# Turned activations stored to DRAM by the mixer and loaded by the 16 shared expert tiles

### What is the reference?

```python
h = _L0_tok_ref(x, scharr)                     # 16 images x 256 rows x 256
h = h + _L0_attn_ref(_layernorm(h), ...)       # mixer
h = h + _L0_ffn_ref(_layernorm(h), ...)        # experts
# _L0_ffn_ref, x_flat = 4096 rows of 256:
shared = silu(x_flat @ shared_w1.T) @ shared_w2.T          # hidden 1024
gate_logits = x_flat @ gate_w.T                            # 8 experts, top 2, softmax
selected = sum over the chosen e of gate_e * (silu(x_flat @ w1_e) @ w2_e)
return shared + selected
```

### What does the change do?

A third DRAM tensor, `x_turned`, holds the turned rows of each image. The mixer stores `xnT` into it; shared tiles load from it, and ScalarE and VectorE make the halves straight out of the loaded tile. The sorted tiles keep the gather from `x_rows` and their transposes.

```diff
+        xtd = nc.dram_tensor("x_turned", (NIMG * P, 2 * W), F32).ap()
 # mixer, SyncE
-                    sp.wait_ge(s_xnout, 16 * 2)
+                    sp.wait_ge(s_xtout, 16 * 2)
                     for r in range(2):
-                        sp.dma_start(m["xt"][r], m["xd"][r * T:(r + 1) * T, :].rearrange("(m p) w -> p m w", p=P)).then_inc(
+                        sp.dma_start(m["xt"][r], m["xtd"][r * P:(r + 1) * P, :].rearrange("p (k t) -> p k t", k=KC)).then_inc(
                             m["s_xtile"][r], 16)
+            def lg(b, p):
+                wait(sp, s_ntc, b + 1)
+                alone(sp)
+                sp.dma_start(m["xtd"][bass.ds(b * P, P), :].rearrange("p (k t) -> p k t", k=KC), m["xnT"]).then_inc(s_xtout, 16)
 # mixer, ScalarE
             def t3(b, p):
                 act.wait_ge(s_nt, b + 1)
                 wait(act, s_lg, b)
+                wait(act, s_xtout, 16 * b)
                 A(m["xnT"], R1[:, :].rearrange("p (k t) -> p k t", k=KC), ACT.Copy).then_inc(s_ntc, 1)
 # experts, SyncE
             def load(i, r, row):
-                wait(sp, s_tx, i - 1)
-                sp.dma_start(xt[r], rows(m["xd"], row)).then_inc(s_x[r], 16)
+                wait(sp, s_xl, i - 1)
+                sp.dma_start(turned(r), m["xtd"][row // 2:row // 2 + P, :].rearrange("p (k t) -> p k t", k=KC)).then_inc(s_x[r], 16)
...
-            sp.wait_ge(s_nout, 32)
+            sp.wait_ge(s_ntc, 1)
+            sp.dma_start(m["xtd"][NTOK // 2 - P:NTOK // 2, :].rearrange("p (k t) -> p k t", k=KC), m["xnT"]).then_inc(s_nout, 16)
+            sp.wait_ge(s_nout, 48)
 # experts, GpSimd: gather(i)
-                wait(pool, s_tx, i - 1)
+                wait(pool, s_xl, i - 1)
 # experts, ScalarE (VectorE's x_lo reads the same src)
-            def x_hi(i, r):
-                wait(act, s_tx, i + 1)
-                A(xT[r][0], TX[:, :].rearrange("p (k t) -> p k t", k=KC), ACT.Copy, scale=S_FX).then_inc(s_xh, 1)
+            def x_hi(i, r, gathered):
+                if gathered:
+                    wait(act, s_tx, i - (S1 - 1))
+                    src = TX[:, :].rearrange("p (k t) -> p k t", k=KC)
+                else:
+                    x_ready(act, i, r)
+                    src = turned(r)
+                wait(act, s_l1, 4 * i - 4)
+                A(xT[r][0], src, ACT.Copy, scale=S_FX).then_inc(s_xh, 1)
 # experts, TensorE
             def shared(i, r):
                 l1(i, r, 0)
-                if not isinstance(i, int) or i + 1 < n_all:
-                    tx(i + 1, 1 - r)
                 l2(i - 1, 1 - r, 0)
...
-            tx(0, 0)
             l1(0, 0, 0, range(0, 2))
...
-            tx(1, 1)
...
-            tx(2, 0)
...
-            tx(S2, S2 % 2)
             l2(S2 - 2, S2 % 2, unit_of(S2 - 2))
             l1(S2, S2 % 2, 0)
-            tx(S2 + 1, (S2 + 1) % 2)
```

More of the change, by code:

```diff
@@ L108, in build @@
         m = dict(
-            h_dram=h_dram, xd=xd, sd=sd, slot_init=slot_init, ident=ident, logits=logits, tok_no=tok_no, slots=slots,
+            h_dram=h_dram, xd=xd, xtd=xtd, sd=sd, slot_init=slot_init, ident=ident, logits=logits, tok_no=tok_no, slots=slots,
             pairs=pairs, tile_expert=tile_expert, iota_e=iota_e, tri=tri, ones=ones, ff=ff, psum=psum, rest=rest)
@@ L343, in mixer_block @@
         s_prev, s_wst, s_lo = sem("xprev_in"), sem("weights_in"), m["s_lo"]
-        s_hout, s_xnout = sem("h_stored"), sem("xn_stored")
+        s_hout, s_xnout, s_xtout = sem("h_stored"), sem("xn_stored"), sem("xnT_stored")
         s_xfill = sem("spare_rows_filled")
@@ L476, in _ @@
             sp.dma_start(m["sd"].rearrange("(p j) c -> p (j c)", p=P), m["slot_init"]).then_inc(s_xfill, 16)
-            program(sp, dict(split=grey, w=w, px=px, t3=t3))
+            program(sp, dict(split=grey, w=w, px=px, t3=t3, lg=lg))
             sp.wait_ge(s_hout, 16 * (NIMG - 1))
             sp.wait_ge(s_xnout, 16 * (NIMG - 1))
+            sp.wait_ge(s_xtout, 16 * (NIMG - 1))
             sp.wait_ge(s_xfill, 16 * 5)
@@ L1237, in expert_block @@
         xt = m["xt"]
+        turned = lambda r: xt[r].rearrange("p m w -> p (m w)").rearrange("p (k t) -> p k t", k=KC)
         xT = [[a.take(KC * T, F16).rearrange("p (k t) -> p k t", k=KC) for _ in range(2)] for _ in range(2)]
@@ L1260, in alone, with x_ready @@
             eng.sem_inc(s_on, 1)
+        def x_ready(eng, i, r):
+            if isinstance(i, int) and i >= S2:
+                wait(eng, s_x[r], 16 * len([k for k in (*range(S1), *range(S2, i + 1)) if k % 2 == r]))
+            else:
+                wait(eng, s_x[r], 8 * uses(i, r))
         def uses(i, r):
@@ L1372, in _ @@
                                     ALU.pow).then_inc(s_nrs, 1)
-            pool.wait_ge(s_nout, 32)
+            pool.wait_ge(s_nout, 48)
             pool.wait_ge(s_slots, 1)
@@ L1410, in h_hi, with tile @@
                   scale=S_FH).then_inc(s_hh, 1)
-            def step(i, r):
+            def tile(i, r, gathered):
                 for n in range(4):
@@ L1416, in step, with in_front_of_shared, in_front_of_sorted @@
                 if not isinstance(i, int) or i + 1 < n_all:
-                    x_hi(i + 1, 1 - r)
+                    x_hi(i + 1, 1 - r, gathered)
+            def in_front_of_shared(i, r):
+                tile(i, r, False)
+            def in_front_of_sorted(i, r):
+                tile(i, r, True)
             def splitting(i, r):
-                step(i, r)
+                tile(i, r, False)
                 for q in range(2):
@@ L1424, in splitting @@
                     A(ff[0][:, bass.ds(k * n_w + late0, n_w)], stage[q], ACT.Copy, scale=S_FW).then_inc(s_wh, 1)
-            x_hi(0, 0)
+            x_hi(0, 0, False)
             for n in range(4):
@@ L1432, in _ @@
                     A(m["xnT"], PRE[:, :].rearrange("p (k t) -> p k t", k=KC), ACT.Copy).then_inc(s_ntc, 1)
-            x_hi(1, 1)
+            x_hi(1, 1, False)
             act.wait_ge(s_diff, 1)
@@ L1439, in _ @@
             tiles(act, splitting, 4, n_splitting)
-            tiles(act, step, n_splitting, n_all)
+            tiles(act, in_front_of_shared, n_splitting, S1 - 1)
+            tiles(act, in_front_of_sorted, S1 - 1, S2 - 1)
+            for i in range(S2 - 1, n_all):
+                tile(i, i % 2, False)
         @block.vector
@@ L1445, in _, with x_lo @@
             STT = v_.scalar_tensor_tensor
-            def x_lo(i, r):
+            def x_lo(i, r, gathered):
                 wait(dve, s_xh, i + 1)
-                STT(xT[r][1], TX[:, :].rearrange("p (k t) -> p k t", k=KC), S_FX, xT[r][0], ALU.mult,
-                    ALU.subtract).then_inc(s_xl, 1)
+                src = TX[:, :].rearrange("p (k t) -> p k t", k=KC) if gathered else turned(r)
+                STT(xT[r][1], src, S_FX, xT[r][0], ALU.mult, ALU.subtract).then_inc(s_xl, 1)
             def h_lo(i, r):
@@ L1480, in split, with front @@
                     STT(ff[1][:, at], stage[q], S_FW, ff[0][:, at], ALU.mult, ALU.subtract).then_inc(s_wl, 1)
-            def front(i, r):
+            def front(i, r, gathered=False):
                 h_lo(i, r)
                 if not isinstance(i, int) or i + 1 < n_all:
-                    x_lo(i + 1, 1 - r)
+                    x_lo(i + 1, 1 - r, gathered)
             def shared(i, r):
@@ L1495, in sorted_ @@
             def sorted_(i, r):
-                front(i, r)
+                front(i, r, True)
                 y_sorted(i - 1, 1 - r)
@@ L1504, in _ @@
             last.then_inc(s_nmv, 1)
-            x_lo(0, 0)
+            x_lo(0, 0, False)
             dve.wait_ge(s_nrs, 1)
@@ L1525, in _ @@
             tiles(dve, splitting, 3, n_splitting)
-            tiles(dve, shared, n_splitting, S1)
-            front(S1, S1 % 2)
+            tiles(dve, shared, n_splitting, S1 - 1)
+            front(S1 - 1, (S1 - 1) % 2, True)
+            y_shared(S1 - 2, S1 - 2, S1 % 2)
+            front(S1, S1 % 2, True)
             y_shared(S1 - 1, S1 - 1, (S1 - 1) % 2)
@@ L1531, in _ @@
                 sorted_(i, i % 2)
-            tiles(dve, sorted_, S1 + 4, S2 + 1)
+            tiles(dve, sorted_, S1 + 4, S2 - 1)
+            for i in range(S2 - 1, S2 + 1):
+                front(i, i % 2)
+                y_sorted(i - 1, (i - 1) % 2)
             for i in range(S2 + 1, n_all):
@@ L1544, in unit_of @@
                 return pe.value_load(m["tile_expert"][0:1, bass.ds(i - S1, 1)], min_val=0, max_val=NE * UNIT)
[L1546 to L1551, removed]
             def transposed(i, r):
@@ L1559, in transposed @@
                 last.then_inc(s_tx, 1)
-            def tx(i, r):
-                x_ready(i, r)
-                transposed(i, r)
             def tx_gathered(i, r):
```

### What does the profiler show before the change?

The page is one execution under the profiler, slowest core; times in us unless marked ns, Lnnn a source line. Parts: engine busy times, 40 slices in busy tenths (PEclk is TensorE's granted clock), DMA queues, the critical chain, the costliest instruction groups (busy, mean ns, idle before and its releaser), DMA issues.

```text
span 1231.7 us, 29051 instructions
## 1 busy us (share of the span) xinstructions
PE 1137.7 (92%) x9822; PEld 970.5 (79%) x9823; DVE 773.8 (63%) x1483; ACT 711.7 (58%) x1320; POOL 507.4 (41%) x531
## 2 busy tenths in 40 slices
PE   2699999999999999997789999999999999999998
PEld 1477777777777777776678998899998999998997
DVE  6578898989989898887377553333433343433332
ACT  2567766767767776665257754445554445544443
POOL 0233434444434444443007772344554445544421
PEclk9889999999999999998589999999999999999999
DMA  5112022222222111222116532133322233222335
GB/s 177 44 44 76 25 74 79 77 77 60 77 77 77 57 53 61 78 69 69 56 48 206 197 123 69 36 50 51 51 44 46 47 51 51 47 45 46 58 44 171
DMA packets 61987, 88.97 MB, mean 72 GB/s; under 512 B 8882, under 2 KB 52578, under 8 KB 61874
## 3 DMA queue, kind: packets, MB, share of 16 engines
q1 hardware_dynamic: 44290, 65.64, 17.1%
q0 software_dynamic: 17072, 20.61, 10.5%
q10 hardware_dynamic: 576, 2.09, 0.5%
HBM read 56.41 MB, written 26.88 MB: 68 GB/s over the span
## 4 chain that ended last, share of the span: by engine, by line
PE 48%; DVE 2%; ACT 1%; issue 0%; DVEq 0%
PE bank L329 15%; PE bank L331 15%; PE bank L330 15%; PE bank L1557 2%; ACT scratch L1404 0%; DVE scratch L1449 0%; DVE scratch L1464 0%; ACT scratch L1409 0%; DVE scratch L1456 0%; ACT L1404 0%; ACT scratch L1399 0%; DVE ffn_hi L1158 0%; DVE ffn_hi L1181 0%; DVE ffn_hi L1116 0%; DVE ffn_hi L1119 0%
## 5 line engine op out<-in xcount | busy, mean ns | idle before, releaser
L1404 ACT ACTIVATE scratch<-bank 128x512 f32<-128x512 f32 x220 | 130.8, 595 | 261.1 <-PE bank L331 243.6
L331 PE MATMUL bank<-scratch,ffn_lo 128*128 128x256 f16 x1008 | 277.3, 275 | 0.0
L1456 DVE SCALAR_TENSOR_TENSOR scratch<-scratch 128x512 f16<-128x512 f32 x220 | 152.1, 695 | 173.8 <-ACT scratch L1409 173.8
L329 PE MATMUL bank<-scratch,ffn_hi 128*128 128x256 f16 x880 | 241.7, 275 | 4.4 <-DVE scratch L1449 4.4
L329 PE MATMUL bank<-ffn_hi,scratch 128*128 (+1 forms) x880 | 241.1, 274 | 4.5 <-DVE scratch L1464 4.5
L330 PE MATMUL bank<-scratch,ffn_hi 128*128 128x256 f16 x880 | 241.6, 274 | 0.0
L331 PE MATMUL bank<-ffn_hi,scratch 128*128 (+1 forms) x880 | 241.1, 274 | 0.0
L330 PE MATMUL bank<-ffn_lo,scratch 128*128 (+1 forms) x880 | 241.1, 274 | 0.0
L1365 POOL DMA_INDIRECT h_sum<-scratch x78 | 125.6, 1610 | 207.1 <-DVE scratch L1471 195.2
L329 PE MATMUL bank<-scratch 128*128 128x256 f16 (+3 forms) x512 | 145.3, 297 | 30.8 <-PEq L186 24.2
L331 PE MATMUL bank<-scratch 128*128 128x256 f16 (+3 forms) x512 | 146.2, 296 | 0.0
(11 more groups left out here) (222 smaller groups left out, 2457.1 us busy)
## 6 DMA issues: line engine op xcount, KB each, us to landing
scratch<-in_x SPq DMA_DIRECT2D x16, 768.0 KB, 5.8
scratch<-in_w_ffn SPq DMA_DIRECT2D x16, 640.0 KB, 5.7
ffn_lo<-in_w_ffn SPq DMA_DIRECT2D x16, 512.0 KB, 3.7
h_sum<-scratch SPq DMA_DIRECT2D x29, 256.0 KB, 3.3
ffn_hi<-ffn_hi SPq DMA_DIRECT2D x16, 448.0 KB, 6.3
x_rows<-scratch SPq DMA_DIRECT2D x16, 256.0 KB, 4.3
scratch<-x_rows SPq DMA_DIRECT2D x16, 256.0 KB
scratch<-h_sum SPq DMA_DIRECT2D x16, 256.0 KB, 3.0
```

The source lines that it names most:

```text
L329: pe.matmul(out, a[0], b[0], start=start, stop=False, skip_group_check=True)
L331: return pe.matmul(out, a[1], b[0], start=False, stop=stop, skip_group_check=True)
L1404: A(hs[n % 2], H[n][:, :], ACT.Silu, scale=inv1).then_inc(s_silu, 1)
L1456: STT(hT[r][1][:, c, :], hs[n % 2].rearrange("p (c t) -> p c t", c=2), S_FH, hT[r][0][:, c, :], ALU.mult, ALU.subtract).then_inc(s_hl, 1)
```

### How fast was the old version?

| | |
|---|---|
| profiled execution, time | 1233.73 us |
| its span | 1231.7 us |
| TensorE busy | 1137.7 us (92%) |
| VectorE, ScalarE, GpSimd busy | 773.8, 711.7, 507.4 us |
| TensorE busy from 700 to 760 us (shared tiles) | 60.00 of 60.00 us |
| TensorE busy from 820 to 1150 us (sorted tiles) | 330.00 of 330.00 us |
| TensorE busy from 60 to 600 us (mixer) | 494.85 of 540.00 us |
| share of the 16 DMA engines from 60 to 600 us | 0.22 |
| longest wait of TensorE from 600 to 860 us, on VectorE's addition of a shared tile (L1464) | 3.5 us, once |
| landing of an `x_rows` store of 256 KB | 4.3 us median |

### What happened to the run time?

Change in run time: -0.42%.

The kernel with the change takes 1228.01 us (median of 9 runs, 1223.57 to 1231.49), the kernel before 1233.39 us in the same series: a ratio of 0.9958, 95% interval 0.9939 to 0.9978, or 5.2 us less (2.7 to 7.5). One execution of the kernel before took 1296.59 us, in a slow state, and the ratio leaves it out.

The account below looks back on a forecast made before the run. The mixer was held bound by per-image chains over TensorE and VectorE, the expert stage by TensorE except in tiles 0 to 2 (routing on VectorE). Savings of 6.9 us, against at most 1 us for stores, gave 1227 us, range 1222 to 1232.

Parts of the forecast that it names:

- 13 groups of fp32 transposes: Shared tiles 3 to 12 and 52 to 54, where TensorE is the bound: 13 x 0.44 = 5.7 us saved.
- a start of the stage 1.24 us earlier: Start of the expert stage: some 0.8 us from ScalarE starting at once, another 0.44 from tile 1's transposes.
- price of a group: Four fp32 transposes in a shared tile take 0.44 us of TensorE's time in the chain of waits.
- three groups at the end: Transposes of tiles 52 to 54, where TensorE is the bound, counted at 0.44 us each.
- The start of the stage: Expert stage, tile 0: ScalarE starts at once, VectorE has its statistics first until about 610.7; some 0.8 us won.
- Tile 1's transposes: Expert stage: they stand ahead of the gate's last logits, on which the routing hangs; 0.44 us won without them.
- The added 256 KB stores: Mixer, each image: the store fits a 15 us gap in the queue, behind the shifted rows; at most 1 us.
- Halves read from SBUF: Shared tiles: ScalarE and VectorE make the two fp16 halves out of SBUF at about the old cost.
- The later gather: It waits for VectorE's half instead of the transpose, under 2 us later with a tile of slack.

### Why was the prediction nearly right, and where its sum was off?

The prediction said 1227 us (1222 to 1232), 6.9 us less than before, by TensorE's time for 13 groups of fp32 transposes and a start of the stage 1.24 us earlier. Measured: 1228.01 us, 5.2 us less (ratio 0.9958, 0.9939 to 0.9978).

**The main cause.** TensorE no longer spends 0.44 us on four transposes in each shared tile, in the stretches that TensorE bounds; there are 12 such groups, those of tiles 4 to 12 and of 52 to 54. Put back as transposes that nobody needed, in those 12 places, the kernel took 1232.82 us, 1.0002 of the kernel before (0.9985 to 1.0020): all of the gain was gone. Between VectorE's additions of tile 1 and tile 10 lie nine of them: 98.25 us before, 94.32 after, and 98.25 again with the idle transposes put back. The prediction's price of a group, 0.44 us read off the chain of waits, was right: three groups at the end were to bring 1.3 us and brought 1.31.

**One group too many behind the wait.** The prediction counted tiles 3 to 12, ten groups, as bound by TensorE. But TensorE runs the transposes of tile i+1 before the second layer of tile i-1: those of tile 3 stood at 640.94 us, ahead of the 3.5 us wait for VectorE that ended at 645.09. Without them the wait is 4.0 us. With 32 idle transposes in that very place (3.5 us of TensorE) the wait shrank to 0.58 us and the kernel took 1226.80 us, no more than with the change alone. So 9 groups counted in that stretch, not 10.

**The clock took back part of what came sooner.** Behind that wait the granted clock is at its lower level, 1.2 of 2.4 GHz (0.50), in both kernels. TensorE resumed at 644.52 us after the change and at 645.09 before, but the matmuls' spacing fell from 0.21 to 0.11 us at 650.4 in both. So the stretch at half clock became 0.57 us longer, and only 3 more matmuls were done in it (28 for 25), which are worth 0.33 us at full clock. The rest was lost: from the addition of tile 0 to that of tile 1 it took 9.14 us and not 8.91. The three traces with the change and an unfilled wait have 9.08 to 9.25 there, the two without the change 8.90 and 8.91. The prediction had no term for this 0.23 us. Filling the wait with transposes kept the clock at 1.00.

The Trainium skill ("TensorE: Matmul & The Clock Gate", Part 1) has the clock at two levels and lets it fall after idle time; the trace agrees (0.50 and 1.00). The same page (Part 4, "PE-mode transpose") says that the full clock does not engage for transposes; here it was kept at 1.00 through 3.66 us of nothing but fp32 transposes, and the measurement decides.

**A wait at the first sorted tile.** TensorE also waits for VectorE's half of tile 13, the first sorted one, 1.49 us before and 1.59 after; it is not quite so that TensorE has no idle time worth naming between 700 and 1150 us. Before and after:

```profile
763.71 0.28 PE L329 MATMUL bank<-scratch,ffn_hi 128*128 128x256 f16 x1 [1.49 <-DVE scratch L1449]
```

```profile
759.55 0.28 PE L330 MATMUL bank<-scratch,ffn_hi 128*128 128x256 f16 x1 [1.59 <-DVE scratch L1484]
```

From the addition of tile 10 to this half it took 11.57 us and not 11.47, and 11.57 too with the idle transposes put back, so this 0.10 us is not TensorE's own time. ScalarE began its half 0.74 us behind the start of the tile's transposes where it had been 0.63 us; why is not shown.

**The start of the stage.** The prediction had 0.8 us won here, as ScalarE need no longer wait for the transposes of tile 0. The first matmul did come 0.9 us sooner (1.60 us behind the start of the stage, not 2.50), but the clock rose about 6.6 us behind that start in both kernels (6.40 to 7.05 over six traces). All of the first 24 matmuls ran at half clock, not 19 of them, and 0.40 us was left at their end. With one idle group of transposes put at the start, 22 did and 0.13 us more was won, where bringing back the old clock would have won 0.6: what ate the gain is that the matmuls came forward into the stretch at half clock, and not, for the most part, that the transposes were missing.

**Tile 1's transposes, 0.44 us, were not on the path.** The prediction put them there because they stood ahead of the gate's last logits. TensorE began them 0.84 us sooner, counted from the start of the stage (10.58 us before, 9.74 after), but VectorE copies them only behind its halves of tile 0 and tile 1, and these follow those of ScalarE, which had been busy without a break since 616.98 (before) and 616.39 (after). The end of this before:

```profile
621.20 0.58 ACT L1399 ACTIVATE scratch<-bank 128x512 f16<-128x512 f32 x1
...
621.94 0.68 DVE L1449 SCALAR_TENSOR_TENSOR scratch<-bank,scratch 128x512 f16<-128x512 f32 x1
622.54 0.16 DVE L1512 COPY scratch<-bank 128x16 f32<-128x16 f32 x1
```

And after:

```profile
620.61 0.61 ACT L1424 ACTIVATE scratch<-scratch 128x512 f16<-128x512 f32 x1
...
621.34 0.68 DVE L1484 SCALAR_TENSOR_TENSOR scratch<-scratch 128x512 f16<-128x512 f32 x1
621.94 0.17 DVE L1546 COPY scratch<-bank 128x16 f32<-128x16 f32 x1
```

Counted from the start of the stage, the copy came 0.41 us sooner (12.85 and 12.44 us), which is what the start had brought, and 0.37 us were left when the routing ended.

**The sum, mended:** 0.37 (start, up to the end of the routing) - 0.23 (clock) + 3.93 (nine groups) - 0.10 (first sorted half) + 1.31 (three groups) = 5.28 us. These are stretches of the two traces laid end to end, so they add up by construction; what is shown apart is the price and the number of the groups. The expert stage became 5.28 us shorter (618.70 to 613.42), the whole kernel 5.2.

**What held.** The added 256 KB stores fit the gap in the mixer's queue and cost nothing that can be seen: alone in the kernel before they gave 1.0002 (0.9984 to 1.0020), which leaves room for up to 2.5 us; twelve steps of the mixer took 33.5 to 36.4 us each after the change and 33.4 to 36.3 before; and the expert stage's 5.28 us already make up the whole gain. Halves read from SBUF cost ScalarE 0.61 us (0.63 in tile 0) and not 0.60. The later gather was harmless: in the sorted stretch, 820 to 1150 us, TensorE was busy for 330.00 of 330.00 us, as before. That the outcome lay in the range does not say that the terms were right. The groups were one too many (0.44 us), tile 1's term was nothing (0.44), the start was worth half (0.4 too much), and the clock and the first sorted half (0.23 and 0.10) had no term; and the runs' own scatter (2.7 to 7.5 us of gain) would have hidden it. The stage marks of the traces show it.

### What carries over to other kernels?

Ahead of a removed piece of work, look for the next wait of the same engine: whatever stands between the last bound stretch and that wait is free, and in a pipelined loop this is a matter of issue order, not of the tile's number. An engine's earlier start counts only for the consumer that waits for it last, so follow the in-order queue of the consumer too. And where TensorE comes out of a wait at half clock, matmuls that are brought forward into that stretch gained only about half here: 0.33 of 0.57 us in one place, 0.40 of 0.9 in the other.

### What did the runs show of the hardware?

- Filling a wait of 4.0 us with transposes that nobody reads kept the granted clock at 1.00, where it was 0.50 for the next 27 matmuls without them; 0.89 us of the time to the first sorted tile was won, most of the rest went into a new wait of 1.74 us for VectorE. The ratio to the kernel before was 0.9946 (0.9930 to 0.9962) against 0.9958 (0.9939 to 0.9978) for the change alone, so on whole times a gain by it is not shown.
- The point at which the clock rose to full hardly followed TensorE's own start: 616.22 and 616.2 us before and after, with first matmuls at 612.19 and 611.10; 650.4 us in both, with resumed work at 645.09 and 644.52. Counted from the start of the stage the first of these points lay at 6.40 to 7.05 us in six traces.
- A group of four 128x128 fp32 transposes takes 0.44 us of TensorE at full clock.
- With the same mixer code four profiled executions reached the expert stage between 607.8 and 615.5 us, and over the whole span their mean granted clock was 0.971, 0.971, 0.968 and 0.964, the higher with the shorter spans (1224.3, 1226.2, 1231.2, 1237.7 us). From there to the last addition nearly the same code repeated within 0.2 us (613.42, and 613.23 with one idle group at its start; 618.70 and 618.74 for the two kernels with all transposes). Differences of a few microseconds are read from marks within a stage, not from whole spans.
